# A graph attention layer: the first chunk's source rows taken from x through the node phase, base rows in three parts, order check near the end

## Chip, cores and metric

The kernel runs on one core of one Trainium2 chip. The metric is the device time of one execution in microseconds (us); the number given is the median of several runs.

## What is computed

Node rows are normalised, passed through a ReLU and projected; each edge gathers the projected row of its source node; two softmaxes over the edges of each destination node weight the sums. The edges arrive sorted by destination.

```python
def reference(x, src, dst, edge_attr_128, W_src, W_dst, W_edge, attn_src, attn_dst, attn_edge):
    h = jnp.maximum(_layernorm(x, axis=-1), 0.0)
    return x + _L0_gnn_ref(h, edge_attr_128, W_src, W_dst, W_edge, attn_src, attn_dst, attn_edge, src, dst)

def _L0_gnn_ref(X, X_edge, ...):                 # N_NODES 6250, N_EDGES 100000, H 4, D 32
    h_src = (X @ W_src.T).reshape(n, H, D)
    h_dst = (X @ W_dst.T).reshape(n, H, D)
    e_src = jnp.einsum('nhd,hd->nh', h_src, attn_src)
    e_dst = jnp.einsum('nhd,hd->nh', h_dst, attn_dst)
    a = _edge_softmax(_leaky_relu(e_src[src] + e_dst[dst]), dst, n)
    h_neigh = jax.ops.segment_sum(a[:, :, None] * h_src[src], dst, num_segments=n)
    h_edge = (X_edge @ W_edge.T).reshape(-1, H, D)
    e_edge = jnp.einsum('ehd,hd->eh', h_edge, attn_edge)
    a2 = _edge_softmax(_leaky_relu(e_edge + e_dst[dst]), dst, n)
    h_edge_agg = jax.ops.segment_sum(a2[:, :, None] * h_edge, dst, num_segments=n)
    return (h_dst + h_neigh + h_edge_agg).reshape(n, H * D)
```

## The kernel before

The 6250 node rows are 49 tiles of 128, taken in quads of four (the node phase): VectorE makes the moments and half of the centred rows, GpSimd the other half, TensorE turns and projects them, ScalarE applies the ReLU and writes rows of 136 floats, which SyncE stores into a table in DRAM. Once all of the table is in DRAM, GpSimd starts to gather from it by source index, 128 rows with each indirect DMA; the 100,000 edges are 49 chunks of 16 tiles (the last has 14). The buffers of gathered rows are three deep: the gathers of chunk c wait for the messages of chunk c-3 and for the indices of chunk c, which SyncE loads. Ahead of the first chunk VectorE also prepares marks, checks that the edges are in order, and adds the base rows (x plus the h_dst part) for all 13 quads; SyncE stores them twice, to `base` and to `out`, and waits for those stores before it goes on to load the indices of chunk 3. Then for each chunk TensorE projects the edges, VectorE computes the softmax and the messages, and TensorE aggregates them.

Of the kernel before, what the change touches and what calls it, by code (L numbers as in the profile page):

```python
# [25 lines left out]
I32 = mybir.dt.int32  # L26
# [4 lines left out]
P = 128  # L31
# [17 lines left out]
QUAD = 4  # L49


def gnn_program(nc, x, src_t, dst_t, dst_runs, half_marks, tile_marks, dst_line, edge, w_src, w_dst, w_edge,
# [18 lines left out]
    with ctx:  # L71
# [6 lines left out]
        def sem(name):  # L78
# [76 lines left out]
        line = rows[:, BUFS - 1, :, :].rearrange("p t f -> p (t f)")[:, 0:tiles + 1].bitcast(I32)  # L155
        line_steps = msg_memory[:, 4 * tiles:5 * tiles]
# [48 lines left out]
            node_bn node_mv var_ready std_ready inv_ready normed_v normed_g n_turned ht_ready n_proj node_rows b_proj  # L205
            parts_step parts_ready base_added table_out base_out fill_out
            marks_ready line_step unfit_ready order_turned order_known
# [49 lines left out]
        pairs = [range(t, min(t + 2, node_tiles)) for t in range(0, node_tiles, 2)]  # L257
# [3 lines left out]
        fills = [quad[k:k + 4] for k in range(0, len(quad), 4)]  # L261

# [4 lines left out]
        def _(sp):  # L267
# [4 lines left out]

            x_tiles = x.rearrange("(t p) f -> p t f", p=P)
# [7 lines left out]
            def load(c, i, q):  # L281
                sp.dma_start(idx[:, q, :], src_t[:, bass.ds(c * TILES, TILES)]).then_inc(idx_in[q], 16)
# [64 lines left out]
            def step(c, i, q):  # L347
# [56 lines left out]
        def _(g_):  # L404
# [8 lines left out]
            def center(b):  # L413

                g_.wait_ge(S["node_mv"], quad[b][-1] + 1)
# [45 lines left out]
        def _(pe):  # L461
# [12 lines left out]
            def node_turn(b):  # L474
                pe.wait_ge(S["normed_v"], b + 1)
                if len(quad[b]) > 2:
                    pe.wait_ge(S["normed_g"], b + 1)
                wait(pe, S["ht_ready"], b - 1)
                for t in quad[b]:
                    last = pe.transpose(turn_ps[b % 2][:, (t % QUAD) * P:(t % QUAD + 1) * P], normal[:, b % 2, t % QUAD, :],  # L480
                                        ident[:, :])
                last.then_inc(S["n_turned"], 1)

            def node_project(b):
                pe.wait_ge(S["ht_ready"], b + 1)
                for k in (2 * b, 2 * b + 1):
                    if k >= len(pairs):
                        break
                    wait(pe, S["node_rows"], 2 * (k - len(pair_ps)) + 2)
                    for t in pairs[k]:  # L490
                        o = (t % 2) * 2 * P
                        last = pe.matmul(pair_ps[k % len(pair_ps)][:, o:o + NROW], ht[:, t, :], w_node[:, 0:NROW],
# [655 lines left out]
```

## Time and profile before

| what | value |
|---|---|
| median of 3 runs | 1052.51 us (1052.19 to 1053.0) |
| profiled execution | 1052.57 us, span 1050.7 us |
| busy: PE, DVE, ACT, POOL | 912.0, 782.9, 333.5, 758.1 us |
| chain that ended last, by engine | POOL 68%, issue 23%, PE 3% |
| node phase: last ACT rows written | 32.1 us |
| node phase: ACT per quad, rows of 4 tiles / ReLU / Sqrt | 1.03 us / 0.5 us / 0.1 us |
| ACT copy of 128x128, from start to start of the next | 0.15 to 0.18 us |
| first table gather on POOL | 39.75 us |
| base rows of all quads added on DVE | 40.94 to 55.9 us |
| order check on DVE | 33.88 to 39.21 us |

The busy times are those of one execution. POOL's gathers follow each other with a short gap, called issue; busy time and gap together are the pace of the gathers. Where a line of the trace groups several instructions (xN), the duration is that of all of them.

### The profile page before, as it was taken

The page shows a single profiled execution, that of the slowest core. Times are in us where ns is not written, and L with a number is a line of the kernel's source. Part 1 is how long each engine was busy: PE and PEld are TensorE (multiplying, and loading weights), DVE is VectorE, ACT ScalarE, POOL GpSimd, SP SyncE. Part 2 cuts the span into 40 slices and gives each one's busy share as a digit, 9 for nine tenths or more (in the row PEclk, how much of TensorE's full clock was granted, in tenths as well). Part 3 has the DMA queues.
Part 4 walks back from the last instruction along what each step waited for, and adds up shares of the span by engine and source line. Part 5 has one row for each costly group of instructions (what it writes and reads, how often), then busy time and mean ns, then how long its engine had stood idle before and what let it go on. Part 6 is the DMA issues. An engine that isn't in the chain of part 4 may idle for free.

```text
span 1050.7 us, 21406 instructions
## 1 busy us (share of the span) xinstructions
PE 912.0 (87%) x5548; PEld 758.1 (72%) x5548; DVE 782.9 (75%) x2092; ACT 333.5 (32%) x768; POOL 758.1 (72%) x814
## 2 busy tenths in 40 slices
PE   6669898988899889889889889889889988979886
PEld 6668776777687678678678668767767767867774
DVE  8767776777786768778678678678777867867765
ACT  6233332333233234233224224323323423323330
POOL 5477777777777777777777777777777777777760
PEclk9879999999899989989989989999989999999999
DMA  9695454454445345445445445444544544544420
GB/s 248 194 336 169 117 165 121 116 152 131 114 122 162 111 125 161 114 119 166 114 116 161 121 114 148 137 114 120 165 114 120 163 116 118 163 118 116 122 59 16
DMA packets 116171, 143.80 MB, mean 137 GB/s; under 512 B 39856, under 2 KB 97072, under 8 KB 109872
## 3 DMA queue, kind: packets, MB, share of 16 engines
q1 hardware_dynamic: 90688, 88.99, 27.1%
q0 software_dynamic: 25024, 54.50, 21.5%
q8 instruction: 11, 0.18, 0.1%
q14 instruction: 16, 0.13, 0.0%
q10 hardware_dynamic: 432, 0.00, 0.0%
HBM read 126.95 MB, written 16.46 MB: 136 GB/s over the span
## 4 chain that ended last, share of the span: by engine, by line
POOL 68%; issue 23%; PE 3%; ACT 2%; DVE 2%; DMA 1%; POOLq 0%; SPq 0%; ACTq 0%
POOL rows L434 68%; PE agg_ps L576 1%; ACT hot_memory L676 1%; DMA table<-hot_memory 1%; PE proj_ps L530 0%; DMA xn<-x 0%; DMA rows<-table,idx 0%; ACT he L665 0%; ACT spread L651 0%; POOLq L234 0%; PE agg_ps L586 0%; DVE bn L770 0%; PE turn_ps L518 0%; POOL normal L418 0%; DVE msg L979 0%
## 5 line engine op out<-in xcount | busy, mean ns | idle before, releaser
L434 POOL DMA_INDIRECT rows<-table,idx x782 | 741.9, 949 | 249.7 <-issue 238.1
L576 PE MATMUL agg_ps<-msg,hot_memory 128*128 128x264 f32 x1568 | 428.4, 415 | 0.3 <-DVE msg L979 0.3
L576 PEld LDWEIGHTS agg_ps<-msg,hot_memory 128*128 128x128 f32 x1568 | 300.7, 205 | 45.2 <-DVE msg L979 0.8
L530 PE MATMUL proj_ps<-w_edge_t,xe 128*128 128x132 f32 x1568 | 274.6, 312 | 0.0
L530 PEld LDWEIGHTS proj_ps<-w_edge_t,xe 128*128 128x128 f32 x1568 | 243.0, 193 | 13.0 <-ACT turned L690 0.2
L690 ACT ACTIVATE turned<-turn_ps 128x512 bf16<-128x512 f32 x196 | 117.0, 597 | 422.1 <-PE turn_ps L518 421.8
L697 ACT ACTIVATE he<-proj_ps 128x432 f32<-128x432 f32 (+1 forms) x294 | 138.8, 489 | 107.1 <-PE proj_ps L531 106.2
L912 DVE TENSOR_REDUCE scan_ps<-he 128x64 f32<-128x192 f32 x49 | 18.6, 380 | 158.3 <-DMA rows<-table,idx 145.5
L531 PE MATMUL proj_ps<-window,turned 128*128 128x12 bf16 x784 | 134.6, 172 | 0.0
L518 PE MATMUL turn_ps<-ident,hot_memory 128*128 128x128 f32 x784 | 130.7, 292 | 2.2 <-DVE hot_memory L843 2.2
L843 DVE TENSOR_TENSOR hot_memory<-wt_ps,rel 128x1024 f32<-128x1024 f32 x98 | 119.3, 1220 | 0.0
L979 DVE TENSOR_TENSOR msg<-he,wt_ps 128x1024 f32<-128x1024 f32 x98 | 119.0, 1215 | 0.0
L976 DVE TENSOR_TENSOR msg<-rows,wt_ps 128x1024 f32<-128x1024 f32 x98 | 118.7, 1211 | 0.0
L518 PEld LDWEIGHTS turn_ps<-ident,hot_memory 128*128 128x128 f32 x784 | 92.1, 148 | 13.7 <-DVE hot_memory L843 2.4
L544 PE MATMUL scan_ps<-ident,z 128*128 128x128 f32 x49 | 16.9, 345 | 87.8 <-DVE z L917 87.7
L544 PEld LDWEIGHTS scan_ps<-ident,z 128*128 128x128 f32 x49 | 7.1, 144 | 106.8 <-DVE z L917 106.8
L719 ACT ACTIVATE agg_sb<-agg_ps 128x264 f32<-128x264 f32 x98 | 37.4, 381 | 137.5 <-PE agg_ps L586 132.7
L531 PEld LDWEIGHTS proj_ps<-window,turned 128*128 128x128 bf16 x784 | 77.1, 98 | 0.0
L586 PE MATMUL agg_ps<-carry_in,carry_hot 128*128 128x264 f32 x98 | 35.7, 451 | 0.0
L550 PEld LDWEIGHTS scan_ps<-ends,group_sel 128*8 128x8 f32 x98 | 4.8, 88 | 42.7 <-DVE ends L928 42.7
L975 DVE COPY msg<-wt_ps 128x64 f32<-128x64 f32 x98 | 26.4, 269 | 10.4 <-PE wt_ps L566 9.2
L947 DVE TENSOR_TENSOR start<-scan_ps,tile_mask 128x32 f32<-128x32 f32 x49 | 9.2, 188 | 32.1 <-PE scan_ps L556 31.9
(109 smaller groups left out, 780.1 us busy)
## 6 DMA issues: line engine op xcount, KB each, us to landing
xe<-edge SPq DMA_DIRECT2D x49, 1024.0 KB
rows<-table,idx POOLq DMA_INDIRECT x782
runs<-dst_runs SPq DMA_DIRECT2D x49, 192.0 KB
base_rows<-base SPq DMA_DIRECT2D x98, 64.0 KB
out<-result SPq DMA_DIRECT2D x98, 64.0 KB
table<-hot_memory SPq DMA_DIRECT2D x12, 272.0 KB, 4.0
xn<-x SPq DMA_DIRECT2D x6, 512.0 KB, 7.0
base<-xn SPq DMA_DIRECT2D x3, 1024.0 KB, 10.2
```

Of the source, the lines that this page charges most:

```text
L434: g_.indirect_dma_start(out=rows[:, q, t, :], out_offset=None, in_=table[:, :], in_offset=bass.IndirectOffsetOnAxis(ap=idx[:, q, t:t + 1], ...
L518: last = pe.transpose(turn_ps[m % 2][:, j * P:(j + 1) * P], hot[:, q, 4 * m + j, :], ident[:, :])
L530: pe.matmul(proj_ps[n % 2][:, o:o + ROW], xe[:, q, t, :], w_edge_t[:, :], start=True, stop=True)
L531: last = pe.matmul(proj_ps[n % 2][:, o + ROW:o + HROW], turned[:, t, :], high[:, q, t // HALF, :, :].rearrange("p a h -> p (a h)"), start= ...
L576: pe.matmul(agg_ps[s][:, 0:G * GC], hot[:, q, t, :], msg[:, t, :, :].rearrange("p g k -> p (g k)"), start=(t == s * HALF), stop=False)
L586: pe.matmul(agg_ps[s][:, 0:G * GC], carry_hot[:, s, :], carry, start=False, stop=True).then_inc(S["agg_done"], 1)
L690: act.activation(turned[:, 4 * m:4 * m + 4, :], turn_ps[m % 2][:, :].rearrange("p (a f) -> p a f", a=4), ACT.Copy).then_inc(S["turned_out" ...
L697: act.activation(he[:, q, packs[n][0]:packs[n][-1] + 1, :], proj_ps[n % 2][:, 0:len(packs[n]) * HROW].rearrange("p (a f) -> p a f", f=HROW ...
L719: act.activation(agg_sb[:, s, :], agg_ps[s][:, 0:G * GC], ACT.Copy).then_inc(S["agg_out"], 1)
L843: v.tensor_tensor(hot[:, q, s * HALF:(s + 1) * HALF, :], bc(steps_ps, 1, HALF), bc(rel[:, bass.ds((2 * c + s) * HALF, HALF)], 2, P), ALU.i ...
L976: v.tensor_tensor(msg[:, a:b, 0:HEADS, 0:DH], rows[:, q, a:b, 0:P].rearrange("p t (h k) -> p t h k", k=DH), w[:, :, 0:HEADS, :].to_broadca ...
L979: v.tensor_tensor(msg[:, a:b, HEADS:G, 0:DH], he[:, q, a:b, 0:P].rearrange("p t (h k) -> p t h k", k=DH), w[:, :, HEADS:G, :].to_broadcast ...
```

## The change

The indices of chunk 0 are loaded first of all. GpSimd gathers the 2048 source rows of chunk 0 from x itself, from the start, and these pass the node phase as 16 more tiles (quads 13 to 16) behind the 49; ScalarE writes them straight into the row buffer of chunk 0. GpSimd therefore gathers 766 tiles from the table and not 782. Of the centred rows, ScalarE now makes two of four in the first eight quads and one of four later, where GpSimd made two of four. The sign of the centred rows is turned and turned back in the ReLU. The loads of the first edges come behind the last store of the table. The base rows are added in three parts: quads 0 to 4 at once, quads 5 to 8 behind the first one-hot tiles of chunk 0, quads 9 to 12 at the end of step 0, behind the softmax and the messages of chunk 0 and the projection of chunk 1. The check of the edge order moves into step 45 of 49. SyncE's stores of base rows, and its place for them ahead of step 1, are as before.

```diff
 
         xn = sb("xn", [P, node_tiles, P])
         normal = sb("normal", [P, 2, QUAD, P])
-        bn = sb("bn", [P, node_tiles, 6])
-        moments = sb("moments", [P, node_tiles, 2])
-        spread = sb("spread", [P, 3, node_tiles])
+        cells = node_tiles + RAW
+        bn = sb("bn", [P, cells, 6])
+        moments = sb("moments", [P, cells, 2])
+        spread = sb("spread", [P, 3, cells])
+        ht_raw = sb("ht_raw", [P, 2, QUAD, P])
+        line = sb("line", [P, tiles + 1], I32)
+        line_steps = sb("line_steps", [P, tiles])
...
         x_parts = [range(t, min(t + 2 * QUAD, node_tiles)) for t in range(0, node_tiles, 2 * QUAD)]
         x_sem = [sem(f"x_part{k}") for k in range(len(x_parts))]
         fills = [quad[k:k + 4] for k in range(0, len(quad), 4)]
 
+        order_at = chunks - 4
+        late = 8
+
+        def mine(who, b):
+
+            shares = {"v": (0, 1), "a": (2, 3), "g": ()} if b < late else {"v": (0,), "a": (1,), "g": (2, 3)}
+            return [j for j in shares[who] if j < len(quads_all[b])]
+
+        def raw_rows(t):
+            c, k = divmod(t - node_tiles, TILES)
+            return rows[:, c, k, :]
+
+        def cell_in(t):
+            return xn[:, t, :] if t < node_tiles else raw_rows(t)[:, 0:P]
+
+        def cell_out(t):
+            return rows_out[:, t, :] if t < node_tiles else raw_rows(t)
+
+        def cell_ht(b, t):
+            return ht[:, t, :] if t < node_tiles else ht_raw[:, b % 2, t - quads_all[b][0], :]
+
+        def raw_tiles(c):
+
+            return max(0, min(TILES, RAW - c * TILES)) if isinstance(c, int) else 0
+
+        def fetched(c, i, q):
+
+            return 16 * (TILES * i + gathers(c) - raw_tiles(q))
...
                 wait(sp, s, value)
                 sp.nop(nofuse=True)
 
+            def load_idx(c, q):
+                sp.dma_start(idx[:, q, :], src_t[:, bass.ds(c * TILES, TILES)]).then_inc(idx_in[q], 16)
+
+            for c in range(2):
+                if raw_tiles(c):
+                    load_idx(c, c)
             x_tiles = x.rearrange("(t p) f -> p t f", p=P)
             for k, some in enumerate(x_parts):
                 part = bass.ds(some[0], len(some))
@@ -279,7 +322,6 @@
                         sp.dma_start(w_in[:, n, :], w).then_inc(S["weights_in"], 16)
 
             def load(c, i, q):
-                sp.dma_start(idx[:, q, :], src_t[:, bass.ds(c * TILES, TILES)]).then_inc(idx_in[q], 16)
                 sp.dma_start(xe[:, q, :, :], edge[bass.ds(c, 1), :, :].rearrange("a p (t f) -> (a p) t f", t=TILES)
                              ).then_inc(x_in[q], 16)
                 sp.dma_start(runs[:, q, :, :], dst_runs[bass.ds(c, 1), :, :].rearrange("a p (k e) -> (a p) k e", k=3)
@@ -315,8 +357,10 @@
                 sp.wait_ge(S["node_rows"], some[-1] + 1)
                 part = bass.ds(some[0], len(some))
                 sp.dma_start(table_tiles[:, part, :], rows_out[:, part, :]).then_inc(S["table_out"], 16)
-                if b == len(quad) - 4:
-                    load(0, 0, 0)
+            for c in range(BUFS):
+                if not raw_tiles(c):
+                    load_idx(c, c)
+            load(0, 0, 0)
             sp.wait_ge(S["table_out"], 16 * (len(quad) + 1))
             sp.wait_ge(S["marks_in"], 16 * 9)
             load_windows(0, 0, 0)
@@ -352,6 +396,7 @@
                 if after:
                     hold(S["z_ready"], c)
                     hold(S["proj_ready"], c * len(packs))
+                    load_idx(after[0], after[2])
                     load(*after)
...
-                wait(g_, S["n_turned"], b - 1)
-                for t in quad[b][2:]:
-                    last = g_.tensor_scalar(normal[:, b % 2, t % QUAD, :], xn[:, t, :], moments[:, t, 0:1], None,
-                                            ALU.subtract)
-                last.then_inc(S["normed_g"], 1)
-
-            for b, some in enumerate(quad):
-                if len(some) > 2:
-                    center(b)
+            def raw_gather(r):
+                c, k = divmod(r, TILES)
+                g_.indirect_dma_start(out=rows[:, c, k, 0:P], out_offset=None, in_=x[:, :],
+                                      in_offset=bass.IndirectOffsetOnAxis(ap=idx[:, c, k:k + 1], axis=0)
+                                      ).then_inc(raw_sem[r // QUAD], 16)
+
+            for c in range(2):
+                if raw_tiles(c):
+                    g_.wait_ge(idx_in[c], 16)
+                    g_.nop(nofuse=True)
+                    for k in range(raw_tiles(c)):
+                        raw_gather(c * TILES + k)
+
+            for b, some in enumerate(quads_all):
+                if mine("g", b):
+                    g_.wait_ge(S["node_mv"], some[-1] + 1)
+                    wait(g_, S["n_turned"], b - 1)
+                    for j in mine("g", b):
+                        last = g_.tensor_scalar(normal[:, b % 2, j, :], cell_in(some[j]), moments[:, some[j], 0:1], -1.0,
+                                                ALU.subtract, ALU.mult)
+                    last.then_inc(S["normed_g"], 1)
             g_.wait_ge(S["table_out"], 16 * (len(quad) + 1))
 
             def step(c, i, q):
                 g_.wait_ge(idx_in[q], 16 * (i + 1))
-                if isinstance(c, int) and c == BUFS - 1:
-                    g_.wait_ge(S["unfit_ready"], 1)
                 wait(g_, S["msg_ready"], 2 * (c - BUFS + 1))
                 g_.nop(nofuse=True)
-                for t in range(gathers(c)):
+                for t in range(raw_tiles(c), gathers(c)):
                     g_.indirect_dma_start(out=rows[:, q, t, :], out_offset=None, in_=table[:, :],
                                           in_offset=bass.IndirectOffsetOnAxis(ap=idx[:, q, t:t + 1], axis=0)
                                           ).then_inc(gather_sem[q], 16)
...
 
 
             def node_turn(b):
-                pe.wait_ge(S["normed_v"], b + 1)
-                if len(quad[b]) > 2:
-                    pe.wait_ge(S["normed_g"], b + 1)
+                some = quads_all[b]
+                for who in "vag":
+                    if mine(who, b):
+                        pe.wait_ge(S["normed_" + who], sum(len(mine(who, o)) > 0 for o in range(b + 1)))
                 wait(pe, S["ht_ready"], b - 1)
-                for t in quad[b]:
-                    last = pe.transpose(turn_ps[b % 2][:, (t % QUAD) * P:(t % QUAD + 1) * P], normal[:, b % 2, t % QUAD, :],
-                                        ident[:, :])
+                for j in range(len(some)):
+                    last = pe.transpose(turn_ps[b % 2][:, j * P:(j + 1) * P], normal[:, b % 2, j, :], ident[:, :])
                 last.then_inc(S["n_turned"], 1)
 
...
-            def node_base(b):
+            def node_base(some):
+                b = some[0] // QUAD
                 if b == 0:
-                    pe.wait_ge(S["node_rows"], node_tiles)
+                    pe.wait_ge(S["node_rows"], cells)
                 wait(pe, S["base_added"], b - 1)
-                for t in quad[b]:
-                    o = (t % QUAD) * P
-                    last = pe.matmul(agg_ps[b % 2][:, o:o + P], ht[:, t, :], w_node[:, NROW:2 * ROW], start=True, stop=True)
+                for j, t in enumerate(some):
+                    last = pe.matmul(agg_ps[b % 2][:, j * P:(j + 1) * P], ht[:, t, :], w_node[:, NROW:2 * ROW],
+                                     start=True, stop=True)
                 last.then_inc(S["b_proj"], 1)
...
@@ -588,6 +641,9 @@
 
             def step(c, i, q):
 
+                if isinstance(c, int) and c == 1:
+                    pe.wait_ge(S["base_added"], len(quad))
+
                 def sums_of(s, t0, t1):
                     if not (isinstance(c, int) and c == 0):
                         aggregate(c - 1, (q - 1) % BUFS, s, t0, t1)
@@ -608,13 +664,20 @@
                 sums_of(1, HALF // 2, HALF)
                 if after:
                     front_rest(*after)
-
-            pe.wait_ge(S["unfit_ready"], 1)
-            pe.matmul(wt_ps[0:1, 0:P], unfit[:, :], ident[:, :], start=True, stop=True).then_inc(S["order_turned"], 1)
-            for b in range(len(quad)):
-                node_base(b)
+                if isinstance(c, int) and c == 0:
+                    for some in quad[len(base_a) + len(base_b):]:
+                        node_base(some)
+                if isinstance(c, int) and c == order_at:
+                    pe.wait_ge(S["unfit_ready"], 1)
+                    pe.matmul(wt_ps[0:1, 0:P], unfit[:, :], ident[:, :], start=True, stop=True
+                              ).then_inc(S["order_turned"], 1)
+
+            for some in base_a:
+                node_base(some)
             turn(0, 0, 0, 0)
             turn(0, 0, 0, 1)
+            for some in base_b:
+                node_base(some)
             front_rest(0, 0, 0)
             over(pe, chunks, BUFS, step)
...
+            def node_center(b):
+                some = quads_all[b]
+                if not mine("a", b):
+                    return
+                act.wait_ge(S["node_mv"], some[-1] + 1)
+                wait(act, S["n_turned"], b - 1)
+                for j in mine("a", b):
+                    last = act.activation(normal[:, b % 2, j, :], cell_in(some[j]), ACT.Identity,
+                                          bias=moments[:, some[j], 0:1], scale=-1.0)
+                last.then_inc(S["normed_a"], 1)
+
             node_std(0)
+            node_center(0)
 
             act.wait_ge(S["w_turned"], 1)
...
             def node_rows(b):
                 act.wait_ge(S["inv_ready"], b + 1)
-                for t in quad[b]:
-                    k = t // 2
-                    if t % 2 == 0:
-                        act.wait_ge(S["n_proj"], k + 1)
-                    o = (t % 2) * 2 * P
-                    act.activation(rows_out[:, t, :], pair_ps[k % len(pair_ps)][:, o:o + NROW], ACT.Copy,
-                                   scale=spread[:, 2, t:t + 1]).then_inc(S["node_rows"], 1)
-
-            for b in range(len(quad)):
+                for n, two in enumerate(pairs_of[b]):
+                    k = pair_of[b] + n
+                    act.wait_ge(S["n_proj"], k + 1)
+                    for j, t in enumerate(two):
+                        o = j * 2 * P
+                        act.activation(cell_out(t), pair_ps[k % len(pair_ps)][:, o:o + NROW], ACT.Copy,
+                                       scale=spread[:, 2, t:t + 1]).then_inc(S["node_rows"], 1)
+
+            for b in range(len(quads_all)):
+                if b + 1 < len(quads_all):
+                    node_center(b + 1)
                 node_relu(b)
-                if b + 1 < len(quad):
+                if b + 1 < len(quads_all):
                     node_std(b + 1)
                 if b:
                     node_rows(b - 1)
-            node_rows(len(quad) - 1)
+            node_rows(len(quads_all) - 1)
 
...
+                some = quads_all[b]
                 for k, part in enumerate(x_parts):
                     if part[0] == some[0]:
                         v.wait_ge(x_sem[k], 16)
+                if some[0] >= node_tiles:
+                    v.wait_ge(raw_sem[b - len(quad)], 16 * QUAD)
                 for t in some:
-                    v.bn_stats(bn[:, t, :], xn[:, t, :]).then_inc(S["node_bn"], 1)
+                    v.bn_stats(bn[:, t, :], cell_in(t)).then_inc(S["node_bn"], 1)
                 for t in some:
                     v.wait_ge(S["node_bn"], t + 1)
                     v.bn_aggr(moments[:, t, :], bn[:, t, :]).then_inc(S["node_mv"], 1)
@@ -775,13 +854,13 @@
                 part = bass.ds(some[0], len(some))
                 v.tensor_scalar(spread[:, 0, part], moments[:, part, 1], EPS, None, ALU.add).then_inc(S["var_ready"], 1)
                 wait(v, S["n_turned"], b - 1)
-                for t in some[:2]:
-                    last = v.tensor_scalar(normal[:, b % 2, t % QUAD, :], xn[:, t, :], moments[:, t, 0:1], None,
-                                           ALU.subtract)
+                for j in mine("v", b):
+                    last = v.tensor_scalar(normal[:, b % 2, j, :], cell_in(some[j]), moments[:, some[j], 0:1], -1.0,
+                                           ALU.subtract, ALU.mult)
                 last.then_inc(S["normed_v"], 1)
 
             def node_inv(b):
-                part = bass.ds(quad[b][0], len(quad[b]))
+                part = bass.ds(quads_all[b][0], len(quads_all[b]))
                 v.wait_ge(S["std_ready"], b + 1)
                 v.reciprocal(spread[:, 2, part], spread[:, 1, part]).then_inc(S["inv_ready"], 1)
...
@@ -801,41 +880,49 @@
             v.tensor_copy(group_sel_t[:, :].rearrange("c (t g) -> c t g", g=G), bc(ident[0:G, 0:G], 1, TILES)
                           ).then_inc(S["consts_done"], 1)
 
-            for b in range(1, len(quad)):
+            for b in range(1, len(quads_all)):
                 node_stats(b)
                 node_inv(b - 1)
-            node_inv(len(quad) - 1)
-
-            v.wait_ge(S["marks_in"], 16 * 9)
-            v.tensor_tensor(rel[:, :].rearrange("p (u t) -> p u t", t=HALF),
-                            dst_sb[:, :].rearrange("p (u t) -> p u t", t=HALF),
-                            bc(hm_i[:, 0, :], 2, HALF), ALU.subtract).then_inc(S["marks_ready"], 1)
-            v.wait_ge(S["consts_done"], 10)
-
-            v.scalar_tensor_tensor(out=carry_sel[:, :], in0=hm_i[:, 2, :], scalar=iota_col[:, 0:1], in1=hm_i[:, 0, :],
-                                   op0=ALU.add, op1=ALU.is_equal).then_inc(S["marks_ready"], 1)
-            v.tensor_tensor(tile_keep[:, :, :], tm_i[:, :, :], tm_j[:, :, :], ALU.is_equal).then_inc(S["marks_ready"], 1)
-            v.tensor_tensor(goes_on[:, :], hm_i[:, 1, :], hm_i[:, 0, :], ALU.is_equal).then_inc(S["marks_ready"], 1)
-            v.wait_ge(S["marks_ready"], 4)
-            v.tensor_tensor(carry_sel[:, :], carry_sel[:, :], goes_on[:, :], ALU.mult).then_inc(S["marks_ready"], 1)
-            v.tensor_scalar(tile_keep[:, :, :], tile_keep[:, :, :], -0.5, 2 * BIG, ALU.add, ALU.mult
-                            ).then_inc(S["marks_ready"], 1)
-            v.wait_ge(S["marks_ready"], 6)
-
-            v.tensor_tensor(line_steps, line[:, 1:tiles + 1], line[:, 0:tiles], ALU.subtract).then_inc(S["line_step"], 1)
-            v.tensor_reduce(extremes[:, 1:2], rel[:, :], AX.X, ALU.min).then_inc(S["line_step"], 1)
-            v.tensor_reduce(extremes[:, 2:3], rel[:, :], AX.X, ALU.max).then_inc(S["line_step"], 1)
-            v.wait_ge(S["line_step"], 3)
-            v.tensor_reduce(extremes[:, 0:1], line_steps, AX.X, ALU.min).then_inc(S["line_step"], 1)
-            v.wait_ge(S["line_step"], 4)
-            v.tensor_tensor(extremes[:, 0:1], extremes[:, 0:1], extremes[:, 1:2], ALU.min).then_inc(S["line_step"], 1)
-            v.wait_ge(S["line_step"], 5)
-            v.tensor_scalar(extremes[:, 0:1], extremes[:, 0:1], 0.0, None, ALU.is_lt).then_inc(S["line_step"], 1)
-            v.tensor_scalar(extremes[:, 2:3], extremes[:, 2:3], float(P - 1), None, ALU.is_gt).then_inc(S["line_step"], 1)
-            v.wait_ge(S["line_step"], 7)
-            v.tensor_tensor(unfit[:, :], extremes[:, 0:1], extremes[:, 2:3], ALU.max).then_inc(S["unfit_ready"], 1)
-            v.wait_ge(S["order_turned"], 1)
-            v.tensor_reduce(any_order[:, :], wt_ps[0:1, 0:P], AX.X, ALU.max).then_inc(S["order_known"], 1)
+            node_inv(len(quads_all) - 1)
+
+            def first_marks():
+
+                v.wait_ge(S["marks_in"], 16 * 9)
+                v.tensor_tensor(rel[:, :].rearrange("p (u t) -> p u t", t=HALF),
+                                dst_sb[:, :].rearrange("p (u t) -> p u t", t=HALF),
+                                bc(hm_i[:, 0, :], 2, HALF), ALU.subtract).then_inc(S["rel_ready"], 1)
+                v.wait_ge(S["consts_done"], 10)
+                v.wait_ge(S["rel_ready"], 1)
+
+            def carry_marks():
+
+                v.tensor_tensor(tile_keep[:, :, :], tm_i[:, :, :], tm_j[:, :, :], ALU.is_equal).then_inc(S["marks_ready"], 1)
+                v.scalar_tensor_tensor(out=carry_sel[:, :], in0=hm_i[:, 2, :], scalar=iota_col[:, 0:1], in1=hm_i[:, 0, :],
+                                       op0=ALU.add, op1=ALU.is_equal).then_inc(S["marks_ready"], 1)
+                v.tensor_tensor(goes_on[:, :], hm_i[:, 1, :], hm_i[:, 0, :], ALU.is_equal).then_inc(S["marks_ready"], 1)
+                v.wait_ge(S["marks_ready"], 3)
+                v.tensor_tensor(carry_sel[:, :], carry_sel[:, :], goes_on[:, :], ALU.mult).then_inc(S["marks_ready"], 1)
+                v.tensor_scalar(tile_keep[:, :, :], tile_keep[:, :, :], -0.5, 2 * BIG, ALU.add, ALU.mult
+                                ).then_inc(S["marks_ready"], 1)
+                v.wait_ge(S["marks_ready"], 5)
+
+            def order_check():
+
+                v.tensor_tensor(line_steps[:, :], line[:, 1:tiles + 1], line[:, 0:tiles], ALU.subtract
+                                ).then_inc(S["line_step"], 1)
+                v.tensor_reduce(extremes[:, 1:2], rel[:, :], AX.X, ALU.min).then_inc(S["line_step"], 1)
+                v.tensor_reduce(extremes[:, 2:3], rel[:, :], AX.X, ALU.max).then_inc(S["line_step"], 1)
+                v.wait_ge(S["line_step"], 3)
+                v.tensor_reduce(extremes[:, 0:1], line_steps[:, :], AX.X, ALU.min).then_inc(S["line_step"], 1)
+                v.wait_ge(S["line_step"], 4)
+                v.tensor_tensor(extremes[:, 0:1], extremes[:, 0:1], extremes[:, 1:2], ALU.min).then_inc(S["line_step"], 1)
+                v.wait_ge(S["line_step"], 5)
+                v.tensor_scalar(extremes[:, 0:1], extremes[:, 0:1], 0.0, None, ALU.is_lt).then_inc(S["line_step"], 1)
+                v.tensor_scalar(extremes[:, 2:3], extremes[:, 2:3], float(P - 1), None, ALU.is_gt).then_inc(S["line_step"], 1)
+                v.wait_ge(S["line_step"], 7)
+                v.tensor_tensor(unfit[:, :], extremes[:, 0:1], extremes[:, 2:3], ALU.max).then_inc(S["unfit_ready"], 1)
+                v.wait_ge(S["order_turned"], 1)
+                v.tensor_reduce(any_order[:, :], wt_ps[0:1, 0:P], AX.X, ALU.max).then_inc(S["order_known"], 1)
 
 
             def one_hot(c, i, q, s):
...
@@ -907,7 +994,10 @@
                     v.wait_ge(S["chain"], d * links + done[0])
 
 
-                v.wait_ge(gather_sem[q], 16 * (TILES * i + gathers(d)))
+                if raw_tiles(d):
+                    v.wait_ge(S["node_rows"], cells)
+                if raw_tiles(d) < gathers(d):
+                    v.wait_ge(gather_sem[q], fetched(d, i, q))
                 v.wait_ge(S["he_ready"], (d + 1) * len(packs))
                 link(v.tensor_reduce(edst_edge, he[:, q, :, ROW:HROW].rearrange("p t (a h) -> p t h a", a=PARTS),
                                      AX.X, ALU.add))
@@ -995,22 +1085,32 @@
                 softmax(c, i, q)
                 if ahead(c, i, q, 2):
                     one_hot(*ahead(c, i, q, 2), 1)
-
-            def node_base(b):
+                if isinstance(c, int) and c == 0:
+                    for some in quad[len(base_a) + len(base_b):]:
+                        node_base(some)
+                if isinstance(c, int) and c == order_at:
+                    order_check()
+
+            def node_base(some):
+                b = some[0] // QUAD
                 v.wait_ge(S["b_proj"], b + 1)
-                for t in quad[b]:
-                    o = (t % QUAD) * P
-                    last = v.scalar_tensor_tensor(out=xn[:, t, :], in0=agg_ps[b % 2][:, o:o + P], scalar=spread[:, 2, t:t + 1],
-                                                  in1=xn[:, t, :], op0=ALU.mult, op1=ALU.add)
+                for j, t in enumerate(some):
+                    last = v.scalar_tensor_tensor(out=xn[:, t, :], in0=agg_ps[b % 2][:, j * P:(j + 1) * P],
+                                                  scalar=spread[:, 2, t:t + 1], in1=xn[:, t, :], op0=ALU.mult, op1=ALU.add)
                 last.then_inc(S["base_added"], 1)
 
-            for b in range(len(quad)):
-                node_base(b)
+            for some in base_a:
+                node_base(some)
+            first_marks()
             v.wait_ge(S["table_out"], 16 * (len(quad) + 1))
             window_parts(0, 0, 0)
-            for c in range(2):
-                for s in range(2):
-                    one_hot(c, 0, c, s)
+            for s in range(2):
+                one_hot(0, 0, 0, s)
+            for some in base_b:
+                node_base(some)
+            for s in range(2):
+                one_hot(1, 0, 1, s)
+            carry_marks()
             run_marks(0, 0, 0)
             over(v, chunks, BUFS, step)
             v.wait_ge(S["msg_ready"], 2 * chunks)

```

## Rows read from the trace of the kernel before

**Rows 1.** The page, costliest groups: POOL's gathers (busy, mean ns | idle before, releaser).

```profile
L434 POOL DMA_INDIRECT rows<-table,idx x782 | 741.9, 949 | 249.7 <-issue 238.1
```

**Rows 2.** Timeline of DVE (start us, us): base rows, first instruction of softmax 0 and 1.

```profile
51.15 2.16 DVE L1003 SCALAR_TENSOR_TENSOR xn<-agg_ps,spread,xn 128x128 f32<-128x128 f32 x8 [0.22 <-PE agg_ps L502]
...
66.70 0.38 DVE L912 TENSOR_REDUCE scan_ps<-he 128x64 f32<-128x192 f32 x1 [5.29 <-ACT he L697]
...
84.77 0.38 DVE L912 TENSOR_REDUCE scan_ps<-he 128x64 f32<-128x192 f32 x1 [1.77 <-ACT he L697]
```

**Rows 3.** Timeline of SyncE: the last stores of base rows, then the indices of chunk 3.

```profile
71.82 3.81 SPq L332 DMA_DIRECT2D base<-xn  x1
75.67 1.30 SPq L333 DMA_DIRECT2D out<-xn  x1
81.50 1.48 SPq L306 DMA_DIRECT2D base_rows<-base  x2
83.17 0.34 SPq L282 DMA_DIRECT2D idx<-src_t  x1
```

More of the change, by code:

```diff
@@ L49 @@
 QUAD = 4
+RAW = 16
 def gnn_program(nc, x, src_t, dst_t, dst_runs, half_marks, tile_marks, dst_line, edge, w_src, w_dst, w_edge,
@@ L256, in gnn_program @@
         quad = [range(t, min(t + QUAD, node_tiles)) for t in range(0, node_tiles, QUAD)]
-        pairs = [range(t, min(t + 2, node_tiles)) for t in range(0, node_tiles, 2)]
+        quads_all = quad + [range(t, t + QUAD) for t in range(node_tiles, cells, QUAD)]
+        pairs_of = [[k for k in (some[0:2], some[2:4]) if len(k)] for some in quads_all]
+        pair_of = [sum(len(k) for k in pairs_of[:b]) for b in range(len(quads_all))]
+        pair_end = [k[-1] + 1 for two in pairs_of for k in two]
+        base_a, base_b = quad[0:5], quad[5:9]
+        raw_sem = [sem(f"raw{k}") for k in range(RAW // QUAD)]
         pair_ps = [proj_ps[0], proj_ps[1], agg_ps[0], agg_ps[1]]
@@ L485, in node_project @@
                 pe.wait_ge(S["ht_ready"], b + 1)
[L486 to L490, printed above, removed]
[L491 to L492 removed]
+                for n, two in enumerate(pairs_of[b]):
+                    k = pair_of[b] + n
+                    if k >= len(pair_ps):
+                        pe.wait_ge(S["node_rows"], pair_end[k - len(pair_ps)])
+                    for j, t in enumerate(two):
+                        o = j * 2 * P
+                        last = pe.matmul(pair_ps[k % len(pair_ps)][:, o:o + NROW], cell_ht(b, t), w_node[:, 0:NROW],
                                          start=True, stop=True)
                     last.then_inc(S["n_proj"], 1)
[L496 removed]
+            def node_base(some):
+                b = some[0] // QUAD
                 if b == 0:
[L498 removed]
+                    pe.wait_ge(S["node_rows"], cells)
                 wait(pe, S["base_added"], b - 1)
[L500 to L502 removed]
+                for j, t in enumerate(some):
+                    last = pe.matmul(agg_ps[b % 2][:, j * P:(j + 1) * P], ht[:, t, :], w_node[:, NROW:2 * ROW],
+                                     start=True, stop=True)
                 last.then_inc(S["b_proj"], 1)
             node_turn(0)
[L506 removed]
+            for b in range(1, len(quads_all)):
                 node_turn(b)
@@ L510, in _ @@
                 node_project(b - 1)
-            node_project(len(quad) - 1)
+            node_project(len(quads_all) - 1)
             def turn(c, i, q, m):
@@ L663, in node_relu @@
                 act.wait_ge(S["n_turned"], b + 1)
-                some = quad[b]
-                act.activation(ht[:, some[0]:some[-1] + 1, :],
-                               turn_ps[b % 2][:, 0:len(some) * P].rearrange("p (t f) -> p t f", f=P), ACT.Relu
-                               ).then_inc(S["ht_ready"], 1)
+                some = quads_all[b]
+                into = ht[:, some[0]:some[-1] + 1, :] if some[0] < node_tiles else ht_raw[:, b % 2, :, :]
+                act.activation(into, turn_ps[b % 2][:, 0:len(some) * P].rearrange("p (t f) -> p t f", f=P), ACT.Relu,
+                               scale=-1.0).then_inc(S["ht_ready"], 1)
             def node_rows(b):
                 act.wait_ge(S["inv_ready"], b + 1)
-                for t in quad[b]:
-                    k = t // 2
-                    if t % 2 == 0:
-                        act.wait_ge(S["n_proj"], k + 1)
-                    o = (t % 2) * 2 * P
-                    act.activation(rows_out[:, t, :], pair_ps[k % len(pair_ps)][:, o:o + NROW], ACT.Copy,
-                                   scale=spread[:, 2, t:t + 1]).then_inc(S["node_rows"], 1)
-            for b in range(len(quad)):
+                for n, two in enumerate(pairs_of[b]):
+                    k = pair_of[b] + n
+                    act.wait_ge(S["n_proj"], k + 1)
+                    for j, t in enumerate(two):
+                        o = j * 2 * P
+                        act.activation(cell_out(t), pair_ps[k % len(pair_ps)][:, o:o + NROW], ACT.Copy,
[3 more added lines that the diff above has]
+                    node_center(b + 1)
                 node_relu(b)
-                if b + 1 < len(quad):
+                if b + 1 < len(quads_all):
                     node_std(b + 1)
@@ L764, in node_stats @@
             def node_stats(b):
-                some = quad[b]
+                some = quads_all[b]
                 for k, part in enumerate(x_parts):
@@ L802, in _ @@
                           ).then_inc(S["consts_done"], 1)
-            for b in range(1, len(quad)):
+            for b in range(1, len(quads_all)):
                 node_stats(b)
                 node_inv(b - 1)
-            node_inv(len(quad) - 1)
-            v.wait_ge(S["marks_in"], 16 * 9)
-            v.tensor_tensor(rel[:, :].rearrange("p (u t) -> p u t", t=HALF),
-                            dst_sb[:, :].rearrange("p (u t) -> p u t", t=HALF),
-                            bc(hm_i[:, 0, :], 2, HALF), ALU.subtract).then_inc(S["marks_ready"], 1)
```

10 lines of the change are left out of this document (3 added, 7 removed).

## Prediction

> GpSimd bounds the kernel: 782 gathers, each 0.95 us busy and 0.30 us of issue [rows 1], one every 1.25 us from 39.75 us on, almost without a wait. The change takes 16 of them out of this stream, 16 x 1.25 = 20 us. Their replacements run in the node phase, where GpSimd has room.
>
> Against that, the node phase grows. ScalarE already spends about 1.63 us on each quad; two more centred tiles make it about 2.1, later 1.9, so I put the table's last store at 38 us and the first table gather at 43, some 3 us later. By the gathers alone the gain would be 17 us.
>
> I do not think that it arrives. Chunk 3 is gathered only once SyncE has loaded its indices, and SyncE first waits for all base rows and their stores. Before, these indices were issued at 83.2 us [rows 3], in time for a gather that came due at 99.8. Now node rows end near 45 us; five base quads, marks, one-hot tiles and four more base quads put softmax 0 near 69 us, against 66.7 [rows 2]. The last base quads follow the projection of chunk 1, which ends just ahead of softmax 1 (84.8 before, so 87); at 1.2 us a quad [rows 2] the twelfth is added near 91. Two stores of 1 MB, about 3.8 us each to issue, and the tail behind them [rows 3] end near 101, so chunk 3's gathers start near 103, where they started at 99.8 before. From there GpSimd's pace rules again, with as many gathers left as before: +3 us. Softmax 1 also comes later, which the three buffers absorb; the order check, about 5 us, falls into VectorE's wait for gathers.
>
> The strongest way to the other side: the stores of base rows drain sooner than I think or do not hold the indices back, and then only the messages of chunk 0 and 1 delay the gathers, for about 1040 us.
>
> I predict 1055 us, range 1040 to 1060; chance of faster 0.3, the same 0.2, slower 0.5.

## The result and the profile after

The changed kernel takes 1066.8 us (median of 4, 1065.7 to 1073.4), against 1052.4 before: ratio 1.0146, 95% interval 1.0109 to 1.0182, so 14 us slower. The execution that was profiled is the slowest of them, 1073.4 us with a span of 1071.6 us; what is read from it as a total is some 7 us too large, and the experiments give the usual size.

The page, costliest groups, and the waits of GpSimd (us in total, times, longest) in the changed kernel:

```profile
L486 POOL DMA_INDIRECT rows<-table,idx x766 | 745.8, 974 | 255.5 <-issue 233.2
```

```profile
POOL rows L486 <- DMA idx<-src_t: 22.3, 1, 22.3
```

The first row answers to [rows 1]. There are 16 gathers fewer and yet 4 us more busy time: one takes 974 ns on average and not 949. The second row is a wait that the kernel before did not have. Its place, in the timeline of GpSimd, is the first gather of chunk 3:

```profile
40.69 1.03 POOL L486 DMA_INDIRECT rows<-table,idx  x1 [0.32 <-issue]
...
81.75 0.95 POOL L486 DMA_INDIRECT rows<-table,idx  x1 [0.30 <-issue]
105.02 0.95 POOL L486 DMA_INDIRECT rows<-table,idx  x1 [22.31 <-DMA idx<-src_t]
106.28 0.95 POOL L486 DMA_INDIRECT rows<-table,idx  x1 [0.31 <-issue]
```

Chunks 1 and 2 are gathered 17 to 19 us earlier than before, and then GpSimd stands still. The timelines of VectorE and SyncE, which answer to [rows 2, 3], show why:

```profile
67.94 0.37 DVE L1002 TENSOR_REDUCE scan_ps<-he 128x64 f32<-128x192 f32 x1
...
87.08 2.16 DVE L1098 SCALAR_TENSOR_TENSOR xn<-agg_ps,spread,xn 128x128 f32<-128x128 f32 x8 [1.93 <-PE agg_ps L554]
89.46 1.38 DVE L1098 SCALAR_TENSOR_TENSOR xn<-agg_ps,spread,xn 128x128 f32<-128x128 f32 x5 [0.22 <-PE agg_ps L554]
90.76 0.37 DVE L1002 TENSOR_REDUCE scan_ps<-he 128x64 f32<-128x192 f32 x1
```

```profile
60.92 2.94 SPq L377 DMA_DIRECT2D out<-xn  x1
90.61 0.37 SPq L376 DMA_DIRECT2D base<-xn  x1
91.03 1.80 SPq L377 DMA_DIRECT2D out<-xn  x1
92.88 4.71 SPq L376 DMA_DIRECT2D base<-xn  x1
97.63 0.95 SPq L377 DMA_DIRECT2D out<-xn  x1
100.86 1.48 SPq L348 DMA_DIRECT2D base_rows<-base  x2
102.53 0.34 SPq L311 DMA_DIRECT2D idx<-src_t  x1
```

SyncE issues nothing from 63.9 to 90.6 us, while it waits for the third part of the base rows; then come the stores, and only behind them the indices, at 102.53 us where it was 83.17 [rows 3]. Chunk 3 starts at 105.0 us. It started at 100.07 us before:

```profile
98.82 0.94 POOL L434 DMA_INDIRECT rows<-table,idx  x1 [0.30 <-issue]
100.07 0.94 POOL L434 DMA_INDIRECT rows<-table,idx  x1 [0.31 <-issue]
101.31 0.94 POOL L434 DMA_INDIRECT rows<-table,idx  x1 [0.30 <-issue]
```

That is 5 us of the loss. The rest grows along the loop: the starts 98.82, 100.07, 101.31 lie 1.249 us apart (the median of all steps), those of the changed kernel, 105.02 and 106.28, 1.260 us. Besides, 47 gathers took over 1.0 us, where there were 16 before. In all, the 734 gathers from chunk 3 on, from the first start to the last, took 935.8 us in this slowest execution and 918.7 us before.

### The profile page after: what moved, and what is told of

Its sections match the earlier page's. It is cut to its first block, busy times and chain, and to the rows that moved or that the text cites. A ratio compares the mean times of both kernels' runs of the same rounds, so it can differ in the third digit from the quotient of the medians.

```text
span 1071.6 us, 21632 instructions
## 1 busy us (share of the span) xinstructions
PE 930.9 (87%) x5596; PEld 768.7 (72%) x5596; DVE 788.2 (74%) x2132; ACT 346.7 (32%) x816; POOL 774.2 (72%) x806
## 4 chain that ended last, share of the span: by engine, by line
POOL 65%; issue 22%; PE 3%; DVE 2%; DMA 1%; POOLq 1%; SPq 0%; ACT 0%; DVEq 0%
POOL rows L486 65%; PE agg_ps L629 1%; DMA base<-xn 1%; PE proj_ps L583 1%; PE agg_ps L554 1%; DVE xn L1098 0%; PE turn_ps L571 0%; DVE hot_memory L930 0%; DMA rows<-table,idx 0%; SPq L377 0%; POOLq L237 0%; DVE tile_keep L899 0%; DMA idx<-src_t 0%; POOLq L72 0%; ACT L787 0%
## 5 line engine op out<-in xcount | busy, mean ns | idle before, releaser
L629 PE MATMUL agg_ps<-msg,hot_memory 128*128 128x264 f32 x1568 | 445.3, 427 | 1.5 <-DVE xn L1098 1.1
L629 PEld LDWEIGHTS agg_ps<-msg,hot_memory 128*128 128x128 f32 x1568 | 305.7, 208 | 49.0 <-DVE xn L1098 1.3
L571 PE MATMUL turn_ps<-ident,hot_memory 128*128 128x128 f32 x784 | 126.2, 285 | 3.7 <-DVE hot_memory L930 3.7
L571 PEld LDWEIGHTS turn_ps<-ident,hot_memory 128*128 128x128 f32 x784 | 88.7, 144 | 14.7 <-DVE hot_memory L930 3.9
L597 PE MATMUL scan_ps<-ident,z 128*128 128x128 f32 x49 | 16.8, 343 | 90.6 <-DVE z L1007 90.6
```

Source lines behind the costliest of these rows:

```text
L571: last = pe.transpose(turn_ps[m % 2][:, j * P:(j + 1) * P], hot[:, q, 4 * m + j, :], ident[:, :])
L629: pe.matmul(agg_ps[s][:, 0:G * GC], hot[:, q, t, :], msg[:, t, :, :].rearrange("p g k -> p (g k)"), start=(t == s * HALF), stop=False)
```

## Experiments

Each comparison is with the kernel before, run on the same chip (1052.4 to 1053.5 us). "Step" is the median time from the start of one gather to the start of the next, over all gathers of the profiled execution.

### Indices of chunk 3 early

```diff
+            for k in range(RAW // QUAD):
+                sp.wait_ge(raw_sem[k], 16 * QUAD)
+            load_idx(BUFS, 0)
             load(0, 0, 0)
...
-                    load_idx(after[0], after[2])
+                    if not (isinstance(c, int) and c == 1):
+                        load_idx(after[0], after[2])
```

> The changed kernel, with the indices of chunk 3 loaded beside those of chunks 1 and 2 and no longer behind the stores of base rows. Theory 1 (the wait for these indices holds the gathers): in the profile of the changed kernel GpSimd waited 22.3 us for them; without that wait chunk 3 is gathered once the messages of chunk 0 are there (83.5 us), the first of its gathers starts near 84 instead of 105.0 us, at most 2 us of wait remain at chunk 4, and the time falls by 18 to 21 us, from 1066.8 to about 1047. Rival (something later than chunk 3 sets the end, VectorE or the other loads of step 1): the gathers of chunk 3 start early but stall again soon, and the time falls by less than 8 us. Theory 2 adds: the step from one gather to the next stays near 1.26 us, since it has nothing to do with the indices, so the time stays above 1040.

Measured: 1054.5 us, ratio 1.0012 (1.0000 to 1.0023), 12 us less than the changed kernel; against the kernel before on its own chip it is 1.1 us slower, where the changed kernel was 14.4. Chunk 3 starts at 84.5 us, released by the messages of chunk 0. But chunk 4 now waits for its own indices, still behind the stores (timeline of GpSimd):

```profile
84.51 0.95 POOL L490 DMA_INDIRECT rows<-table,idx  x1 [1.57 <-DVE msg L1073]
...
111.08 0.95 POOL L490 DMA_INDIRECT rows<-table,idx  x1 [6.74 <-DMA idx<-src_t]
```

The index wait is real and worth over 12 us; I had overlooked that the next chunk would meet it too, so 18 to 21 us were too many. The step stayed at 1.260 us, a second cause that has nothing to do with the indices.

### Placement in SBUF, both ways

```diff
+        pad = sb("pad", [P, 2776])
         zeros = sb("zeros", [P, G * GC])
```

> The kernel before, with one unused tensor of 11104 bytes a partition in front of the tensor of zeros, so that the row buffers, the indices and all that follows lie at the SBUF addresses that they have in the changed kernel. In the trace of before the median step from one gather to the next is 1.249 us, in that of the changed kernel 1.260 us, and that alone is 8 us over 766 gathers. Theory (placement in SBUF makes the longer step): the step becomes 1.260 us here and the time rises by 8 us or more, to about 1061. Rival (the longer step comes from something else in the program or from the chip of that run): the step stays at 1.249 us and the time at 1052.

Measured: 1053.3 us, ratio 0.9999 (0.9989 to 1.0008), step 1.250 us. The addresses don't make the step longer.

The other way, in the changed kernel (its six new or grown tensors moved behind the last tensor, a pad where they were):

```diff
+        pad = sb("pad", [P, 552])
         zeros = sb("zeros", [P, G * GC])
...
         inv = sb("inv", [P, NGRP, G])
+        bn = sb("bn", [P, cells, 6])
...
+        line_steps = sb("line_steps", [P, tiles])
```

> The changed kernel, with its new and grown tensors at the end of SBUF, so that the row buffers and indices keep the addresses that they have in the kernel before. Theory (placement makes the longer step): the median step falls from 1.260 to 1.249 us and the time by 8 us or more, to about 1058. Rival: step and time as in the changed kernel, 1.260 us and 1066.8 us.

Measured: 1068.4 us, ratio 1.0147 (1.0126 to 1.0168), step 1.260 us. The theory of placement in SBUF falls.

### The mask instruction in another form

```diff
-                v.tensor_scalar(keep[:, :, :], same[:, :, :], -0.5, 2 * BIG, ALU.add, ALU.mult
-                                ).then_inc(S["keep_ready"], 1)
+                v.scalar_tensor_tensor(out=keep[:, :, :], in0=same[:, :, :], scalar=2 * BIG,
+                                       in1=bc(no_peak[:, 0:1], 1, 2).to_broadcast([P, 2, P]), op0=ALU.mult, op1=ALU.add
+                                       ).then_inc(S["keep_ready"], 1)
```

> The changed kernel, with VectorE's tensor_scalar that makes the run masks once a chunk (128x256, one source) written as a scalar_tensor_tensor of two sources with the same result. In the trace of the changed kernel 47 gathers took over 1.0 us where the median is 0.955, and nearly all of them overlap that tensor_scalar at their end; in the trace of before there are 16, and these too. Theory (that instruction holds the gather back while it runs): the long gathers vanish and the profiled time falls by about 14 us against the 1073.4 of the profiled run of the changed kernel; the median falls by less if the other executions had fewer collisions, to between 1054 and 1063. Rival (the long gathers come from something else that happens at that point of a chunk): as many long gathers as before, and 1066.8 us. The mask itself takes some 0.15 us longer, which VectorE's wait for gathers absorbs.

Measured: 1068.9 us, ratio 1.0145 (1.0127 to 1.0163), with 30 gathers over 1.0 us; the variant with moved tensors, which keeps the old form, has 28. So that instruction is not the one. The timelines of this run show another beside a long gather, the comparison just ahead of it:

```profile
541.33 1.33 POOL L486 DMA_INDIRECT rows<-table,idx  x1 [0.30 <-issue]
```

```profile
541.41 0.40 DVE L937 TENSOR_TENSOR same<-runs 128x256 f32<-128x256 int32 x1
541.85 0.42 DVE L940 SCALAR_TENSOR_TENSOR keep<-same,no_peak 128x256 f32<-128x256 f32 x1
```

The comparison has both inputs in SBUF and begins 0.08 us after the gather; the gather takes 0.37 us more, about as long as the comparison lasts. In the profile of the changed kernel, 43 of the 47 long gathers and none of the 719 others had this comparison running all the time between 0.09 and 0.18 us after their start; before, 14 of 16 and none of 766. The ends say the same. A long gather ended 0.84 us (median) behind the end of the comparison in the changed kernel and also here, while its distance from the end of the mask, which takes 0.13 us longer in the new form, went from 0.51 to 0.38 us.

### One tensor_scalar ahead of the first gather

```diff
+        spare = sb("spare", [P, P])
...
+            g_.wait_ge(S["ident_done"], 1)
+            g_.tensor_scalar(spare[:, :], ident[:, :], ident[:, 0:1], -1.0, ALU.subtract, ALU.mult)
+
             for c in range(2):
                 if raw_tiles(c):
                     g_.wait_ge(idx_in[c], 16)
```

> The changed kernel, with one extra GpSimd tensor_scalar (128x128, into an unused tensor) ahead of its first gather. In the kernel before, and in its variant with moved tensors, GpSimd ran 24 tensor_scalar instructions before its first gather and the step was 1.249 to 1.250 us; in the changed kernel and its three variants so far the first gather came ahead of any tensor_scalar and the step was 1.260 us. Theory (the kind of instruction that GpSimd ran first sets the step): the step falls to 1.249 us and the time by 8 us, to about 1059. Rival (the step comes from something else in the changed program): 1.260 us and 1066 to 1069 us. The wait for the indices of chunk 3 stays in both cases.

Measured: 1056.2 us, ratio 1.0035 (1.0022 to 1.0047), and the step is 1.249 us. One unused instruction of 0.72 us gives 11 us back. The timeline of GpSimd and the page's row:

```profile
1.62 0.72 POOL L466 TENSOR_SCALAR spare<-ident 128x128 f32<-128x128 f32 x1
3.67 1.16 POOL L461 DMA_INDIRECT rows<-x,idx  x1 [1.33 <-DMA idx<-src_t]
5.13 0.95 POOL L461 DMA_INDIRECT rows<-x,idx  x1 [0.30 <-issue]
```

```profile
L490 POOL DMA_INDIRECT rows<-table,idx x766 | 728.8, 951 | 255.3 <-issue 233.3
```

Four gathers in a row from the table, from the timeline of GpSimd:

```profile
499.07 0.94 POOL L490 DMA_INDIRECT rows<-table,idx  x1 [0.30 <-issue]
500.32 0.94 POOL L490 DMA_INDIRECT rows<-table,idx  x1 [0.30 <-issue]
501.57 0.95 POOL L490 DMA_INDIRECT rows<-table,idx  x1 [0.30 <-issue]
502.82 0.94 POOL L490 DMA_INDIRECT rows<-table,idx  x1 [0.30 <-issue]
```

### One gather ahead of the first tensor_scalar, in the kernel before

```diff
+            sp.dma_start(first_idx[:, :], src_t[:, 0:TILES]).then_inc(first_in, 16)
...
+            g_.wait_ge(first_in, 16)
+            g_.nop(nofuse=True)
+            g_.indirect_dma_start(out=spare[:, :], out_offset=None, in_=x[:, :],
+                                  in_offset=bass.IndirectOffsetOnAxis(ap=first_idx[:, 0:1], axis=0)
+                                  ).then_inc(first_out, 16)
+
             def center(b):
```

> The kernel before, with one extra gather of 128 rows from x into an unused tensor ahead of GpSimd's first tensor_scalar, its indices loaded first of all. Theory (an early gather, ahead of any tensor_scalar, makes every later one 11 ns longer): the step rises from 1.249 to 1.260 us and the time by 8 to 9 us, to about 1062. Rival (something else in the changed program): 1.249 us and 1053 us; the extra gather itself, some 4 us at the start, may move the first quads of the node phase by up to 1 us.

Measured: 1065.5 us, ratio 1.0114 (1.0090 to 1.0139), step 1.260 us. This kernel has none of the change but its order of first use, and loses 13 us, of which 1 us is a later first table gather (40.77 us against 39.75). Its page and timeline:

```profile
L444 POOL DMA_INDIRECT rows<-table,idx x782 | 753.7, 964 | 250.3 <-issue 238.1
```

```profile
3.67 1.12 POOL L419 DMA_INDIRECT spare<-x,first_idx  x1 [2.15 <-DMA first_idx<-src_t]
6.94 1.27 POOL L428 TENSOR_SCALAR normal<-xn,moments 128x128 f32<-128x128 f32 x2 [2.16 <-DVE moments L783]
...
499.25 0.95 POOL L444 DMA_INDIRECT rows<-table,idx  x1 [0.30 <-issue]
500.50 0.95 POOL L444 DMA_INDIRECT rows<-table,idx  x1 [0.30 <-issue]
501.76 0.96 POOL L444 DMA_INDIRECT rows<-table,idx  x1 [0.30 <-issue]
503.02 0.95 POOL L444 DMA_INDIRECT rows<-table,idx  x1 [0.30 <-issue]
```

### Both causes taken away

The tensor_scalar first, the indices of chunk 3 early as above, and those of chunk 4 ahead of the third pair of stores (steps 1 and 2 load none):

```diff
             for some in fills:
+                if some is fills[2]:
+                    for q in (1,):
+                        sp.wait_ge(gather_sem[q], 16 * TILES)
+                        load_idx(BUFS + q, q)
```

> The changed kernel with the extra tensor_scalar ahead of the first gather, and also with the indices of chunk 3 loaded beside those of chunks 1 and 2, and those of chunk 4 loaded between the second and the third store of base rows. Theory (the 22.0 us wait for indices is all that keeps the change from its gain): chunk 3 is gathered from about 84.5 us and chunk 4 from about 106, both held only by the messages of chunks 0 and 1 (83.5 and 105.9 us in the changed kernel); chunk 4 started at 124.3 us with the extra tensor_scalar alone, so the time falls by some 18 us, from 1056.2 to about 1038, near the 1035 that 16 gathers fewer less the later start promise. Rival (VectorE, TensorE or the other transfers of the first chunks become the limit): the gathers start early, wait again in chunks 5 to 8, and the time stays above 1046.

Measured: 1038.3 us, ratio 0.9856 (0.9833 to 0.9879), as the theory had it. No wait for indices is left in GpSimd's table gathers; what remains is the wait for messages:

```profile
POOL rows L498 <- issue: 232.6, 763, 0.4
POOL rows L498 <- DVE msg L1081: 5.9, 3, 3.0
```

## Why the prediction was wrong: the stall was there, but every gather also got slower

The forecast was 1055 us with a range up to 1060; the kernel took 1066.8. The direction was right, and one step failed; it holds most of the loss.

**The main cause.** Of the 14.4 us lost, 10.6 come from the pace of GpSimd's gathers, and 3.8 are left over from a wait for indices that eats all that the removed gathers save. Both were taken apart on the chip. With one unused tensor_scalar ahead of GpSimd's first gather, and nothing else in its work altered, the changed kernel took 1056.2 us, 3.8 us over the kernel before on the same chip (ratio 1.0035, interval 1.0022 to 1.0047). With one unused gather ahead of the first tensor_scalar, the kernel before took 1065.5 us instead of 1052.4. So the change loses most of its time by an accident of order: it makes GpSimd gather at 3.65 us, before it has run any tensor_scalar, where the kernel before had run 24 of them before its first gather.

**The step that failed: "from there GpSimd's pace rules again", at 1.25 us a gather.** The sum took the old pace for the 734 gathers from chunk 3 on, so it let this stretch cost nothing extra. From the first of these starts to the last, the kernel before took 918.7 us. The changed kernel took 929.6 us with its tensors moved and 930.3 with one VectorE instruction rewritten (two runs that left its time at 1068 to 1069 us), and 919.0 us once the unused tensor_scalar came first: 11 us. The median step was 1.260 us and not 1.249, 11 ns or 0.9% more, and 734 x 0.011 = 8 us of it. It was 1.260 us in all five kernels whose first gather came ahead of any tensor_scalar (the changed one, three variants of it, the old one with the extra gather) and 1.249 to 1.250 us in the four whose tensor_scalar came first. Most of the other 3 us come from long gathers: 28 to 47 over 1.0 us in the five kernels of the longer step, 16 or 17 in the four of the shorter.

Moving the tensors in SBUF, in either kernel, changed neither step nor time. The time of the first gather is not the reason either: with the unused tensor_scalar ahead of it, it still came at 3.67 us. An extra instruction also shifts the later ones in GpSimd's program, which no run tests by itself; but the gathers from x and those from the table stand in different places of it, and in each kernel that has both their steps agree within 2 ns. In all nine kernels GpSimd ran memsets, iotas and an affine select before either kind, so these do not bring the shorter step; whether another instruction than a tensor_scalar would is open. Why the order of first use sets the pace, no run shows; that it does is shown both ways.

**The long gathers.** They coincide with VectorE's comparison of the run marks, which reads two inputs in SBUF: in the changed kernel 43 of 47 long gathers had it running from 0.09 to 0.18 us after their start, and none of the 719 others. Each of the 43 ended 0.83 to 0.85 us behind the end of that comparison, however the two had met, as if the gather had stood still until then. By the Trainium skill ("SBUF — State Buffer", Who interferes with whom) a VectorE instruction with two SBUF inputs contends with a GpSimd instruction that reads SBUF. The trace agrees with that if a gather counts as one that reads SBUF, where its indices lie: a gather that began 0.08 us before the comparison took 1.33 us and not 0.96, a delay near the comparison's own 0.40 us. The same section infers that such an instruction leaves the making of descriptors alone, since that needs only the write side; the gathers measured here were longer all the same. Another comparison that VectorE makes twice in each chunk, 1.2 us long and with one of its inputs in PSUM, was running at the same point of 96 gathers of the changed kernel, and these took 0.95 to 0.96 us.

The mask that follows the run-mark comparison was rewritten in another form, and the long gathers stayed (30 with the new form, 28 in a variant with the old), so it is not what makes them. It is perhaps not wholly harmless: in the kernel before, one gather of 1.05 us met only the mask. The comparison itself was not altered in any run, so its part rests on coincidence alone. Why more gathers meet it at the longer step is not shown; the two would have to stand differently to each other in time.

**The wait for indices held.** The prediction said that SyncE would load the indices of chunk 3 only behind the base rows' stores, near 101 us, and that chunk 3 would be gathered from near 103 instead of 99.8. They were issued at 102.5 us and the gather began at 105.0 instead of 100.1; its wait was 22.3 us. The third part of the base rows was added by 90.8 us (the forecast had 91), and the chunk whose gathers had come due at 83 us stood still meanwhile. The 3 us forecast for this were 3.8 us once the pace was restored: a later start of chunk 3, by some 4 to 5 us, less 1 us of a shorter tail. A run with the indices of chunk 3 loaded early, at the longer step, took 1054.5 us: 12 us came back, and 6.7 us moved to the next chunk, whose indices sit behind the same stores.

**The terms of the node phase were near.** ScalarE's period for a quad, with two centred tiles, was 2.18 us (2.1 forecast), then 1.89 (1.9). That fits less well than it looks: a centred tile took 0.29 us from its start to the next, where the table of the profile before has 0.15 to 0.18 us for a copy of this size, which would have made only 1.9 to 2.0. The first table gather came at 40.7 us, not 43, so the phase cost 1 us and not 3, an error without effect here, since the stores set the start of chunk 3. That gather followed 2.5 us behind the issue of the last table store, where 7 us had passed before, with the load of the first edges issued ahead of that store. The first softmax began at 67.9 us (69 forecast). The order check ran from 1002.0 to 1007.1 us inside the loop; the end of the kernel came 30.8 us after the start of the last gather, 31.9 before, so it cost nothing there.

The change also moved other marks of VectorE behind the first gathers. While they were made, one gather took 2.63 us (at 64.7 us); the wait at chunk 3 hides these 1.7 us.

**The gain that was promised is there.** With the tensor_scalar first and the indices of chunks 3 and 4 early, the kernel took 1038.3 us, ratio 0.9856 (0.9833 to 0.9879). The 20 us of 16 gathers, less 1 us of the later first gather, less the two waits at chunks 3 and 4 for the messages of chunks 0 and 1 (2.98 and 2.64 us, of which 0.3 each is the usual gap), less 1.7 us of one gather that VectorE's marks held up, leave 12 to 13 us; 1 us more comes from a shorter tail, and the span of the profiled execution fell by 13.9 us, from 1050.7 to 1036.8. From 142 us on no gather waits for anything but its issue, so GpSimd is the bound from there to the end.

## What to carry to other kernels

Work taken from the engine that bounds a kernel pays only if all that gates this engine moves forward with it: follow the issuing queue in program order, and look for a small load (here 8 KB of indices) that stands behind large stores, for the next chunk as well as for the first that stalls. Where one instruction repeats some 800 times, compare its median step before and after a change down to the nanosecond, since 11 ns were 8 us here; and if it has shifted without a reason, compare what the engine ran first. That one gather or one tensor_scalar ahead of the other decides the pace was seen in these two kernels only, so try it as an experiment and not as a rule. A profile of one execution can be the unlucky one, so size the parts by runs that take one away, not by that page.

## What the runs showed of the hardware

- GpSimd's indirect gathers of 128 rows kept one of two steps from first to last: 1.249 to 1.250 us where a tensor_scalar had run on GpSimd before the first gather, 1.260 us where it had not. Memsets, iotas and an affine select had run first in all of them. Later tensor_scalars did not bring the shorter step back: the changed kernel ran two-operation ones from 23.8 to 40 us and gathered at 1.260 us behind them. Gathers of 512-byte rows from x and of 544-byte rows from the table had the same step (1.26 us in the changed kernel).
- A gather that had VectorE's two-input comparison running 0.09 to 0.18 us after its start ended 0.835 to 0.837 us (medians of the five kernels of the longer step) behind the comparison's end, and 0.824 to 0.825 us in the four of the shorter. The difference is about that of the step, 11 ns, so the extra time seems to lie behind this point of a gather (an estimate from coincidences).
- The number of long gathers varies: 47 in the profiled execution of the changed kernel (1073.4 us), 28 with its tensors moved and otherwise the same program (1068.2 us).
- A tensor_scalar of two operations on 128x128, with source and result in SBUF, took 0.71 to 0.80 us on GpSimd in the changed kernel, where the one of one operation took 0.59 to 0.69 us in the kernel before.
